# Four fused cross-attentions: the rotary half-swap moved from ScalarE copies to DMAs

### Which function is being tuned?

```python
def _rotate_half(x):
    x1, x2 = jnp.split(x, 2, axis=-1)
    return jnp.concatenate([-x2, x1], axis=-1)
def _apply_rope(x, cos, sin):
    return x * cos[None, None] + _rotate_half(x) * sin[None, None]
q = (h @ Wq).reshape(bsz, q_len, NH, HD).transpose(0, 2, 1, 3)   # 16 heads of 64
k = (kv @ Wk).reshape(bsz, k_len, NKV, HD).transpose(0, 2, 1, 3) # third layer: 4 heads
q = _apply_rope(q, cos_q, sin_q)
k = _apply_rope(k, cos_k, sin_k)
scores = jnp.einsum('bhqd,bhkd->bhqk', q, k) / math.sqrt(HD) + attention_mask
attn = jnp.einsum('bhqk,bhkd->bhqd', softmax(scores), v)
```

### What was edited?

ScalarE copies the whole projection once, 128 partitions wide, from PSUM to a new SBUF tile (`rope_raw`, `rope_kraw`), as soon as the matmuls are done. SyncE then issues four DMAs, each of 32 rows, from this tile to the swapped places. VectorE takes its cosine product from the new tile and waits for that copy. The PSUM bank goes free with the copy. In the second attention the K projection stands at head 0, part 1 (before: head 1, part 0), and the sums at heads 4 and 6 (before: 3 and 4). In the third the K projection stands at head 1 (before: 2) and the sum of K at head 5 (before: 4).

```diff
--- before.py
+++ after.py
@@ -117,12 +117,12 @@
            (5, 0): "GK", (5, 1): "G", (6, 0): "K", (6, 1): "G", (7, 0): "KG"},
           {"K": [0, 2], "V": [0, 2], "Q": [1], "T": [1], "W": [1], "G": [1]}, {"Q_own": 0, "Q_position": 1, "Q_content": 6, "split": 3}),
     Layer(1, 64, KEYS1, [(0, KEYS1)],
-          {(0, 0): "Q", (1, 0): "K", (1, 1): "V", (3, 0): "T", (5, 0): "W"},
-          {"Q": [0], "V": [0], "W": [1], "K": [1], "T": [1]}, {"Q_sum": 3, "K_sum": 4, "split": 6}),
+          {(0, 0): "Q", (0, 1): "K", (1, 1): "V", (3, 0): "T", (5, 0): "W"},
+          {"Q": [0], "V": [0], "W": [1], "K": [1], "T": [1]}, {"Q_sum": 4, "K_sum": 6, "split": 6}),
     Layer(2, 64, C, WIDE,
-          {(0, 0): "Q", (2, 0): "K", (4, 0): "T", (5, 0): "V", (6, 0): "W"},
+          {(0, 0): "Q", (1, 0): "K", (4, 0): "T", (5, 0): "V", (6, 0): "W"},
           {"Q": [2], "V": [2], "W": [1], "K": [1], "T": [1]},
-          {"Q_sum": 3, "K_sum": 4, "Q_hi": 4, "K_hi": 6, "Q_lo": 5, "K_lo": 6, "split": 7}),
+          {"Q_sum": 3, "K_sum": 5, "Q_hi": 4, "K_hi": 6, "Q_lo": 5, "K_lo": 6, "split": 7}),
     Layer(3, 16, C, WIDE,
           {(0, 0): "QK", (1, 1): "K", (2, 0): "V", (4, 1): "T", (5, 1): "W"},
           {"Q": [0], "K": [1, 2], "V": [0, 2], "T": [2], "W": [2]}, {"split": 4}),
@@ -180,6 +180,7 @@
         qf = [sb(f"queries{p}", [P, UH, T]) for p in range(2)]
         qsw, qcos = sb("rope_swapped", [P, 4, T]), sb("rope_cos", [P, 4, T])
         ksw, kcos = sb("rope_kswapped", [P, 4, T]), sb("rope_kcos", [P, 4, T])
+        qraw, kraw = sb("rope_raw", [P, 4, T]), sb("rope_kraw", [P, 4, T])
     if n == 2:
         Kst = [sb(f"kstack{p}", [P, 2, CE], F32R) for p in range(2)]
         Qh = [sb(f"q_hi{p}", [P, UH, T], F32R) for p in range(2)]
@@ -187,6 +188,7 @@
         qf, kf = sb("queries", [P, 4, T]), sb("keys", [P, CE])
         qsw, qcos = sb("rope_swapped", [P, 4, T]), sb("rope_cos", [P, 4, T])
         ksw, kcos = sb("rope_kswapped", [P, C]), sb("rope_kcos", [P, C])
+        qraw, kraw = sb("rope_raw", [P, 4, T]), sb("rope_kraw", [P, C])
 
         rsb, cosr, sinr = sb("rs", [P, C]), sb("cos_rs", [P, C]), sb("sin_rs", [P, C])
     if n == 3:
@@ -238,7 +240,8 @@
     split_hi, split_lo = (nc.alloc_semaphore(f"a{n}_{k}") for k in ("split_hi", "split_lo"))
     if n in (1, 2):
         ot_hi = sig("ot_hi", W_O, 1)
-        swp = {k: sig(f"{k}_swapped", W_N, 1) for k in "QK"}
+        raw_out = {k: sig(f"{k}_raw", W_N, 1) for k in "QK"}
+        swp = {k: sig(f"{k}_swapped", W_N, 4, 16) for k in "QK"}
         cosd = {k: sig(f"{k}_cos", W_N, 1) for k in "QK"}
         sind = {k: sig(f"{k}_sin", W_N, 1) for k in "QK"}
         roped = {k: sig(f"{k}_roped", W_N, 1) for k in "QK"}
@@ -265,7 +268,7 @@
         order.append((k, number, L.banks[k][number % len(L.banks[k])]))
     uses = {at: [m for m, (other, _) in enumerate(flat) if other == at] for at in parts}
 
-    free = dict(done, **(swp if n in (1, 2) else {}))
+    free = dict(done, **(raw_out if n in (1, 2) else {}))
 
     def bank_free(pe, u, m):
 
@@ -490,13 +493,12 @@
 
     @block.vector
     def _(dve):
-        def rope(u, j, par, k, m):
-
-            _, _, bank = order[m]
+        def rope(u, j, par, k):
+
             npar = 1 - par
             tile, swapped, cosb = (qf, qsw, qcos) if k == "Q" else ((Kn if n == 1 else kf), ksw, kcos)
             wide = n == 1 or k == "Q"
-            src = aux[bank][:, 0:4 * T].rearrange("p (t q) -> p t q", t=4) if wide else aux[bank][:, 0:C]
+            src = (qraw if k == "Q" else kraw)[:, :, :] if wide else kraw[:, :]
             cos = W["cosq"] if k == "Q" else (W["cosk"] if n == 1 else cosr)
             if n == 2 and k == "K" and par == 1:
                 dve.wait_ge(tables, 2 * (batch_of(j, par, 1) + 1))
@@ -605,8 +607,8 @@
                                                    Qh[npar][rr, a:UH:4, :].bitcast(F32), ALU.mult, ALU.subtract)
                 ins.then_inc(done["Q"].sem, 1)
             if k in "QK" and n in (1, 2):
-                dve.wait_ge(aux_mm[k].sem, aux_mm[k].at(u))
-                rope(u, j, par, k, m)
+                dve.wait_ge(raw_out[k].sem, raw_out[k].at(u))
+                rope(u, j, par, k)
             if k == "T" and n in (1, 2):
                 dve.wait_ge(ot_hi.sem, ot_hi.at(u))
                 dve.tensor_tensor(OTs[1][:, :], src[:, 0:L.ot * T], OTs[0][:, :].bitcast(F32), ALU.subtract).then_inc(done["T"].sem, 1)
@@ -792,18 +794,15 @@
                 ins.then_inc(qhi3.sem, 1)
             if k in "QK" and n in (1, 2):
 
-                act.wait_ge(cosd[k].sem, cosd[k].at(u))
+                act.wait_ge(aux_mm[k].sem, aux_mm[k].at(u))
 
                 act.wait_ge(roped[k].sem, roped[k].at(u - 1))
-                for r in range(4):
-                    o = 32 * (r ^ 1)
-                    if n == 1 or k == "Q":
-                        dst = (qsw if k == "Q" else ksw)[32 * r:32 * r + 32, :, :]
-                        sv = src[o:o + 32, 0:4 * T].rearrange("p (t q) -> p t q", t=4)
-                    else:
-                        dst, sv = ksw[32 * r:32 * r + 32, :], src[o:o + 32, 0:C]
-                    ins = act.copy(dst, sv)
-                ins.then_inc(swp[k].sem, 1)
+                if n == 1 or k == "Q":
+                    dst = (qraw if k == "Q" else kraw)[:, :, :]
+                    sv = src[:, 0:4 * T].rearrange("p (t q) -> p t q", t=4)
+                else:
+                    dst, sv = kraw[:, :], src[:, 0:C]
+                act.copy(dst, sv).then_inc(raw_out[k].sem, 1)
             if k == "V":
                 act.wait_ge(aux_mm["V"].sem, aux_mm["V"].at(u, i))
                 if i == 0:
@@ -1035,6 +1034,12 @@
                 src = row(io["res"], j)
                 sp.wait_ge(done["W"].sem, done["W"].at(u - 1))
                 sp.dma_start(xres[:, :], src).then_inc(batch_sem["res_in"], 16)
+            if n in (1, 2) and runs(W_N, u):
+                for k, full, turned in (("Q", qraw, qsw), ("K", kraw, ksw)):
+                    sp.wait_ge(raw_out[k].sem, raw_out[k].at(u))
+                    for r in range(4):
+                        o = 32 * (r ^ 1)
+                        sp.dma_start(turned[32 * r:32 * r + 32], full[o:o + 32]).then_inc(swp[k].sem, 16)
             if par == 0 and runs((0, UNITS - 4), u):
                 rs_next = rs_src(j + 1, P) if n == 2 else None
                 ctx_next, xT_next = ctx_src(j + 1) if n != 1 else xT_src(j + 1), xT_src(j + 1)
```

### What did one profiled run look like?

How to read it: one execution, slowest core, us unless ns; L and a number is a source line. 1 busy time by engine, 2 the same in 40 slices (tenths; PEclk the granted TensorE clock), 3 DMA queues, 4 the chain that set the end, 5 groups by cost and what they waited for, 6 DMA issues and landing times. The chain is left out here.

```text
span 5933.3 us, 129684 instructions
## 1 busy us (share of the span) xinstructions
PE 5175.2 (87%) x38469; PEld 4724.8 (80%) x38469; DVE 3629.4 (61%) x10398; ACT 3678.6 (62%) x9987; POOL 1164.4 (20%) x836
## 2 busy tenths in 40 slices
PE   2889898999999787888887979999999898999999
PEld 1777787777778686777776868888888798888988
DVE  3666666666666564555555657777776665555565
ACT  3566656666666454666664468888888345666665
POOL 0333333333333100111110012222221000000000
PEclk9999999999999897999998989999999899999999
DMA  4333333333333311000001121111111111111111
GB/s 140 102 101 103 101 103 99 102 101 103 102 99 102 119 37 42 15 15 15 16 15 39 45 71 43 41 46 45 41 43 37 38 42 47 41 42 43 42 41 33
DMA packets 286032, 363.51 MB, mean 61 GB/s; under 512 B 93014, under 2 KB 269392, under 8 KB 285904
## 3 DMA queue, kind: packets, MB, share of 16 engines
q1 hardware_dynamic: 285904, 361.88, 21.2%
HBM read 234.25 MB, written 127.56 MB: 61 GB/s over the span
## 5 line engine op out<-in xcount | busy, mean ns | idle before, releaser
L461 PE MATMUL a_ps<-a_values,a_probsT 121*100 121x64 f32 (+2 forms) x10240 | 1208.9, 247 | 202.0 <-ACT a_probsT L879 109.7
L461 PEld LDWEIGHTS a_ps<-a_values,a_probsT 121*100 121x100 f32 (+1 forms) x10240 | 1092.4, 168 | 329.7 <-ACT a_probsT L879 149.1
L765 ACT ACTIVATE a_scores<-a_scores,a_expbias 100x361 f32<-100x361 f32 (+1 forms) x2048 | 1118.1, 548 | 229.5 <-DVE a_recip L669 100.4
L446 PE MATMUL a_ps<-w_ident,a_scores 100*121 100x100 f32 (+1 forms) x5120 | 871.6, 268 | 30.9 <-ACT a_scores L765 29.1
L446 PEld LDWEIGHTS a_ps<-w_ident,a_scores 100*121 100x121 f32 (+1 forms) x5120 | 774.1, 185 | 85.3 <-ACT a_scores L765 63.7
L642 DVE CUSTOM_DVE_ANT_0 a_scores<-a_ps,a_mask 100x361 f32<-100x361 f32 x1024 | 544.9, 532 | 323.6 <-PE a_ps L430 200.1
L941 POOL TENSOR_TENSOR a_src_lo<-a_src,a_src_hi 128x724 fp32r<-128x724 f32 (+1 forms) x128 | 192.0, 1500 | 2182.4 <-ACT a_src_hi L873 2182.3
L879 ACT COPY a_probsT<-a_ps 121x300 f32<-121x300 f32 (+1 forms) x1024 | 375.6, 367 | 349.6 <-PE a_ps L446 340.9
L926 POOL TENSOR_TENSOR a_scores<-a_scores,w_cmask 100x1444 f32<-100x1444 f32 x128 | 386.8, 3022 | 1009.6 <-DMA a_scores<-relpos_skew 1002.1
L663 DVE COPY a_probsT<-a_ps 121x300 f32<-121x300 f32 (+1 forms) x1024 | 423.4, 413 | 194.6 <-PE a_ps L446 191.6
L642 DVE CUSTOM_DVE_ANT_0 a_scores<-a_ps,a_scores 100x361 f32<-100x361 f32 x512 | 272.0, 531 | 372.8 <-POOL a_scores L926 188.0
(11 more groups left out here) (251 smaller groups left out, 12637.0 us busy)
## 6 DMA issues: line engine op xcount, KB each, us to landing
relpos_skew<-a_relpos SPq DMA_DIRECT2D x128, 718.8 KB
a_scores<-relpos_skew SPq DMA_DIRECT2D x128, 564.1 KB
a_src<-in_ctxT SPq DMA_DIRECT2D x96, 361.0 KB, 3.2
a_ctx_v<-in_ctxT SPq DMA_DIRECT2D x64, 361.0 KB, 3.1
attn_out<-a_yout SPq DMA_DIRECT2D x96, 100.0 KB
f_y<-attn_out SPq DMA_DIRECT2D x24, 400.0 KB
x_normT<-f_zT SPq DMA_DIRECT2D x48, 200.0 KB, 3.4
a_queriesT<-x_normT SPq DMA_DIRECT2D x96, 100.0 KB, 2.1
```

Of the source, the lines that this page charges most:

```text
L446: mm = pe.transpose(ptb[i % 2][0:cn, t * T:(t + 1) * T], S[wpar][:, i, c0:c0 + cn], W["ident"][0:T, 0:T])
L461: mm = pe.matmul(out, PT[i % 2][0:cn, t * T:(t + 1) * T], v, start=(t == 0), stop=(t == last))
L765: act.activation(s, s, ACT.Exp, bias=nb[wpar][:, i:i + 1], scale=1.0, accum_out=sums[wpar][:, i:i + 1]).then_inc(probs.sem, 1)
```

### How long did it take before?

| | us |
|---|---|
| median of three runs | 5927.83 |
| profiled execution, its own time | 5935.22 |
| span of the profile | 5933.3 |
| second attention, stretch 2500 to 3000: TensorE busy | 438.30 of 500 |
| the same stretch: ScalarE, VectorE, GpSimd busy | 328.36, 269.76, 87.05 |
| third attention, stretch 3600 to 4400: TensorE busy | 755.05 of 800 |
| the same stretch: ScalarE, VectorE, GpSimd busy | 670.13, 569.43, 173.64 |
| granted TensorE clock in both stretches | 1.00 |
| second attention, one unit: sine product of Q starts, sum of Q starts | 2702.87, 2707.71 |
| the same unit: sine product of K starts, sum of K starts | 2705.38, 2709.26 |
| third attention, one unit: sine product of Q starts, sum of Q starts | 3900.03, 3902.92 |
| the same unit: sine product of K starts, sum of K starts | 3903.64, 3906.58 |
| one DMA instruction on SyncE (mask load at 3912.88) | 0.32 |

### What was predicted before the run?

TensorE was taken to set the pace in both attentions, losing time mostly to ScalarE. Of at most 137 us of waits, 63 + 26 = 89 us were counted as gain, giving 5840 us, 5795 to 5892 in 8 of 10 cases.

### Did it help?

The kernel now needs 3.3% less time.

The kernel after takes 5739.75 us, the median of four runs (5729.98 to 5744.32), against 5930.94 us before on the same chip: a ratio of 0.9674, with a 95% interval of 0.9656 to 0.9692. The profiled execution took 5744.32 us with a span of 5742.5 us.

The account below looks back on a forecast made before the run.

Parts of the forecast that it names:

- ScalarE's time holds TensorE up: Second and third attention: four swap copies delay softmax and probability moves; full-width copies free about 2.9 us of ScalarE a unit.
- the undiscounted 84 us: Second attention: TensorE waits 1.31 us a unit for the probability move and Q bank, 84 us; three quarters counted, 63.
- the third attention's ceiling: Third attention: TensorE waits 0.82 us a unit for exponentials, moves and the K bank, at most 53 us; half counted, 26.
- room for a later swap: Both attentions: the swap takes 3.9 us against 2.5; 1.4 us more fits, and three of four sums move later.
- The later swap: Both attentions: copy 0.5, four issues of 0.32 and a landing of about 2.1 us make 3.9 us, against 2.5 before.
- The slow ending that the prediction feared: DMAs landing two or more us later hold VectorE at the sums, 1.5 us a unit; about 6030 us; slower 0.08.

### Why the forecast had the sign right and the size wrong

**The main cause.** ScalarE's swap copies fell from about 3.9 to 1.0 us a unit (one batch and half of the heads; each of the two attentions has 64). In the second attention this shorter turn gave most of the gain by itself: with the DMA swap alone, the K projections and the sums left at their old heads, a unit went from 13.70 to 12.73 us, 62 us in all. In the third it gave only 12 us by itself (17.56 to 17.37), but it let the K projection move one head forward, into time that TensorE otherwise spends waiting, and that gave 104 us more (15.74 with the K projection moved and the sums at their old heads). With the DMA swap in the old order the kernel took 5874 us (61 us less than before); with the new order and the four copies it took 6223 us (288 us more); with both, 5740 us (191 us less). The gain is not a sum of two parts: in the third attention each needs the other.

**Right: ScalarE's time holds TensorE up.** The prediction was that the copies stand in front of other ScalarE work and that a 128-row copy costs no more than a 32-row one. A 128-row copy took 492 ns, one of 32 rows 484. With about as much ScalarE time put back as spare copies that nothing reads, in the new order and with the DMAs, the whole gain was gone: 5946 us with the spare copies ahead of each copy, which also delays the bank and the cosine product, and 6111 us with them behind it, which does not.

**Right for the swap, no term for the later sums: the second attention.** The prediction read TensorE's waits for ScalarE's move (its copy of transposed probabilities out of PSUM) and for the bank, 1.31 us a unit or 84 us, and counted three quarters, 63 us. The swap alone gave 62 us, and other work did sit behind these waits: TensorE then waited 15.0 us in 500 us for VectorE's row maxima. The units of the kernel after went from 13.70 to 12.38 us, which is 84 us: the other 0.37 us a unit, 24 us, came with the later heads of the sums, as the run with the sums alone set back showed (12.75 us). The prediction took these later heads as room for the swap and gave them no gain, so that the whole equals the undiscounted 84 us is chance.

**The step that failed: the third attention's ceiling.** The prediction took matmul waits of 0.82 us a unit as a ceiling of 53 us and counted half, 26 us. The units went from 17.56 to 15.78 us, which is 114 us. The matmul rows were no ceiling: all of TensorE's idle time there, 44.95 of 800 us in 46 units, makes only 63 us in 64 units. A wait also lays bare the load of the next weights, and the profile counts part of that as busy matmul: three transposes took 0.56 us after a wait and 0.46 us in flow. The weight loads' waits for other engines in the same stretch were 92.7 us in 46 units, 2.02 us a unit, and fell to 0.24, about the 1.78 us that was won. This is an account of the loss and no exact rule: with the DMA swap in the old order these waits fell by 0.4 us and the unit by 0.19.

**The second failure: the moved projections were read only as room for a later swap.** The prediction gave them no term. The old order cost 134 us (5874 against 5740). In the third attention, with the K projection at its old place, the cosine product waits for ScalarE's copy, VectorE's move of the first head's probabilities comes late behind it, and TensorE waits 41.6 us for VectorE's moves in 700 us; with the projection one head earlier it stands in that gap and the wait is gone. Setting back only the sums left the unit at 15.74 us there, so it is the projection's place. It pays only with the short copy: with four K copies at that place ScalarE's move came late, TensorE waited 0.66 and 1.74 us in one unit, its clock fell to 1.2 GHz for a stretch, and the units took 21.97 us.

**The later swap: a little later still, and harmless.** The prediction allowed 3.9 us from the start of the copy to the sine product; in one unit of the third attention it was 4.39 us (3807.36 to 3811.75): the four issues took 2.42 us, not 1.28, and the product started 1.45 us behind them, not 2.1. VectorE then stood 0.84 us a unit at the sum of Q, which had been thought to have room, without TensorE waiting for it. The slow ending that the prediction feared, VectorE standing at the sums, did not come in the kernel after. With the old order and the cosine product ahead of the copy VectorE stood up to 2.0 us at the sum of K in the third attention, but of the 99 us that this kernel lost against the old order alone (5973 against 5874) most lay in the second.

**What stays open.** With the spare copies behind the full-width one the kernel took 165 us more than with them ahead. Its unit of the third attention, 21.92 us in the profiled execution, and a wait of 1.70 us with the fall of the clock behind it resemble the kernel with the new order and four copies (21.97 us and 1.74 us), but no run separated wait and clock. Their shares in the 5973 us were not separated either. That TensorE's wait under the old order comes from the late cosine product is read from the timeline: the run that took the product from PSUM brought other losses and did not settle it.

### What carries over to other kernels?

Where TensorE sets the pace, read the waits of its weight loads beside those of its matmuls: a stretch that looks 94% busy can hold more than 10% to win. When a change shortens an engine's turn and also moves work, work out the moved schedule as a term of its own, head by head: which gap does the moved work fill, and who stands behind it in the engine's order? Run each part alone before you credit either.

### What did the runs show of the hardware that was not expected?

- Waits of 0.66 and 1.74 us close together in a busy stretch were followed by a granted clock of 0.50: a matmul of 362 columns went from 0.39 to 0.60 us, and 3600 to 4300 of that run had 0.84 where the kernel before had 1.00.
- DMAs of 32 rows (50.0 KB) between two places of SBUF took SyncE 584 ns each at the median; the mask load took 0.32 us.
- The four such DMAs for Q and four for K of each unit raised the DMA traffic in the third attention from 43 to 74 GB/s, and the units became shorter all the same.
